# A graph layer on one core: who loads the FFN units, when rows are normalised, and how far apart one-hot columns lie

### Which function is being tuned?

```python
xn = layernorm(x)
z  = einsum('ni,hif->nhf', xn, W)                 # 4 heads of 256
e  = leaky_relu((z*a_l).sum(-1)[src] + (z*a_r).sum(-1)[dst], 0.2)
alpha = softmax of e over the edges of one dst
x = x + segment_sum(alpha * z[src], dst) + linear_attention(xn, w_qkv) @ w_o
# FFN with ternary weights and 8-bit activations
w_scale = mean(abs(weight))                       # over all of weight
q_w = sign(weight) * (abs(weight) > 0.5 * w_scale)
x = x + (clip(round(layernorm(x) / i_scale)) @ q_w.T) * w_scale * i_scale + bias
```

### Which lines change?

In words: SyncE loads weight units only; ScalarE issues the load of FFN unit u + 2 after its own sum of unit u. ScalarE normalises a row tile in one pass with a scale and a bias, for which VectorE makes one more product; roots are taken a tile ahead, and the first four weight splits come after the third tile. The running count moves behind the tiles in VectorE's queue, the two total matmuls behind z's step 1, the unit columns behind the routing one-hots, the sum 835 ahead of `take_z(0)`. The one-hots lie in groups of two. Unit columns are loaded into registers one step later, and TensorE's steps after the counts wait for one copied bank at a time. Cut:

```diff
-    BATCH = 8
+    BATCH, TWO = 8, 2
+    BG = BATCH // TWO
-        route_p = at("route_p", [P, RSLOTS, 2, 128, 4], f16, AREA + 24064)
+        route_p = at("route_p", [P, RSLOTS, BG, 128, TWO], f16, AREA + 24064)
...
-        count_iota = at("count_iota", [128, SPART, 4], f16, HOME)
+        count_iota = at("count_iota", [128, SPART, TWO], f16, HOME)
...
-            for k in range(KT - 1):
-
-                sp.wait_ge(w_ready, k + 1)
-                sp.dma_start(w_raw[:, k % QUAD, :], weights[QUAD + k]).then_inc(raw_in[k % QUAD], 16)
-                for s in range(2):
-                    sp.wait_ge(f_abs, 2 * k + s + 1)
-                    sp.dma_start(f_raw[:, s, :], ffn_weights[2 * k + 2 + s]).then_inc(f_in[s], 16)
...
-            with sp.Fori(KT // QUAD + 1, QA) as q:
+            with sp.Fori(1, QA) as q:
                 load_quad(q)
...
             def row(t):
+                if t >= 2:
+                    act.wait_ge(row_t, 2 * (t - 1))
+                act.wait_ge(ln_r, 5 * (t + 1))
+                act.activation(rows[:, t % 2, :], x_sb[:, t, :], ACT.Identity, bias=ln[:, t, 8:9], scale=ln[:, t, 6:7])\
+                   .then_inc(row_ready, 1)
+
+            def root(t):
                 act.wait_ge(ln_s, 5 * t + 5)
                 act.activation(ln[:, t, 1:2], ln[:, t, 0:1], ACT.Sqrt).then_inc(ln_std, 1)
-                if t >= 2:
-                    act.wait_ge(row_t, 2 * (t - 1))
-                act.activation(rows[:, t % 2, :], x_sb[:, t, :], ACT.Identity, bias=ln[:, t, 7:8]).then_inc(row_mid, 1)
-                act.wait_ge(row_mid, t + 1)
-                act.wait_ge(ln_r, 4 * (t + 1))
-                act.activation(rows[:, t % 2, :], rows[:, t % 2, :], ACT.Identity, scale=ln[:, t, 6:7])\
-                   .then_inc(row_ready, 1)
...
                                accum_out=abs_sum[:, u:u + 1]).then_inc(f_abs, 1)
+                if u + 2 < NU:
+                    act.wait_ge(f_abs, u + 1)
+                    act.dma_start(f_raw[:, u % 2, :], ffn_weights[u + 2]).then_inc(f_in[u % 2], 16)
-            row(0)
-            row(1)
+            root(0)
+            root(1)
             for t in range(NT):
+                row(t)
+                if t + 2 < NT:
+                    root(t + 2)
                 split_rows(t)
-                if t == 0:
+                if t == 2:
                     for s in range(QUAD):
                         act.wait_ge(raw_in[s], 16)
                         hi_unit(s)
-                if t + 2 < NT:
-                    row(t + 2)
...
+
+            def row_sums():
                 dve.wait_ge(edge, 10)
                 dve.tensor_tensor_scan(upto[:, 1:], member[:], member[:], 0.0, ALU.add, ALU.max).then_inc(edge, 1)
...
-                    return t[:, BATCH * i:BATCH * (i + 1)].rearrange("p (g o t) -> p g o t", o=1, t=4).broadcast_to([P, 2, n, 4])
+                    return t[:, BATCH * i:BATCH * (i + 1)].rearrange("p (g o t) -> p g o t", o=1, t=TWO).broadcast_to([P, BG, n, TWO])
...
+                dve.wait_ge(ln_r, 5 * t + 4)
+                dve.tensor_tensor(ln[:, t, 8:9], ln[:, t, 7:8], ln[:, t, 6:7], ALU.mult).then_inc(ln_r, 1)
...
+            row_sums()
             codes()
             places()
-            unit_columns()
             dve.wait_ge(row_t, 2 * NT)
             dve.sem_inc(z_used, NT)
             dve.wait_ge(edge, 15)
+            dve.wait_ge(ranked, 13)
             for i in range(NROUTE):
                 route_onehots(i)
+            unit_columns()
             decode()
...
-            take_z(0)
             dve.wait_ge(f_abs, NU)
             dve.reduce_sum(abs_sum[:, NU:NU + 1], abs_sum[:, :NU], axis=AX.X).then_inc(fscale, 1)
+            take_z(0)
...
-                    g, t = j // 4, j % 4
+                    g, t = j // TWO, j % TWO
...
-            pe.wait_ge(masks, 1)
-            pe.matmul(ps[:P, 7, :NB], below[:], row_tot[:], start=True, stop=True)
-            pe.matmul(ps[:P, 7, NB:2 * NB], ones_h[:], row_tot[:], start=True, stop=True).then_inc(totals, 1)
...
                         pe.wait_ge(bank_free, (ci - 1) * NT + (nt + 1))
+                        if not isinstance(ci, int):
+                            pe.wait_ge(count_out, nt + 1)
...
                 step(0, k, k + 1, k % QUAD)
+                if k == 1:
+                    pe.wait_ge(masks, 1)
+                    pe.matmul(ps[:P, 7, :NB], below[:], row_tot[:], start=True, stop=True)
+                    pe.matmul(ps[:P, 7, NB:2 * NB], ones_h[:], row_tot[:], start=True, stop=True).then_inc(totals, 1)
...
                     route(NROUTE - 1)
+                elif k == 1:
                     pe.wait_ge(cols_ready, 1)
...
-                unit_at += load_units(k)
+                if k > 0:
+                    unit_at += load_units(k - 1)
...
-                    slot, g, t = i // BATCH % OHSLOTS, i % BATCH // 4, i % 4
+                    slot, g, t = i // BATCH % OHSLOTS, i % BATCH // TWO, i % TWO
...
-                    if g == 0:
-                        pe.wait_ge(count_out, NT)
```

More of the change, by code:

```diff
@@ L101, in gps_layer @@
         unit_t = at("unit_t", [P, 4, UPAD], f32, AREA + 23136)
-        route_p = at("route_p", [P, RSLOTS, 2, 128, 4], f16, AREA + 24064)
-        route_c = at("route_c", [P, RSLOTS, 2, TILES, 4], f16, AREA + 32256)
+        route_p = at("route_p", [P, RSLOTS, BG, 128, TWO], f16, AREA + 24064)
+        route_c = at("route_c", [P, RSLOTS, BG, TILES, TWO], f16, AREA + 32256)
         alr = at("alr", [P, 2, D], f32, TERN)
         HOME = AREA + 61568
-        count_iota = at("count_iota", [128, SPART, 4], f16, HOME)
+        count_iota = at("count_iota", [128, SPART, TWO], f16, HOME)
         unit_col = at("unit_col", [P, UPAD], i32, HOME + 1696)
@@ L114, in gps_layer @@
         OH_AT = [AREA + 40960 + 5376 * i for i in range(3)] + [CNT + 5376 * i for i in range(3)] + [GAT + 4224]
-        onehot_d = [at(f"onehot_d{i}", [128, 2, P, 4], f16, o) for i, o in enumerate(OH_AT)]
-        onehot_s = [at(f"onehot_s{i}", [128, 2, SPART, 4], f16, o + 2016) for i, o in enumerate(OH_AT)]
+        onehot_d = [at(f"onehot_d{i}", [128, BG, P, TWO], f16, o) for i, o in enumerate(OH_AT)]
+        onehot_s = [at(f"onehot_s{i}", [128, BG, SPART, TWO], f16, o + 2016) for i, o in enumerate(OH_AT)]
         wo_hi = at("wo_hi", [128, KT, D], f32r, AREA)
@@ L337, in _ @@
                                pattern=[[-1, 128]], channel_multiplier=1).then_inc(consts, 1)
-            pool.iota(count_iota[:], [[1, SPART], [0, 4]], base=0, channel_multiplier=0,
+            pool.iota(count_iota[:], [[1, SPART], [0, TWO]], base=0, channel_multiplier=0,
                       allow_small_or_imprecise_dtypes=True).then_inc(consts, 1)
@@ L730, in count_onehots @@
             def count_onehots(i):
-                slot, g = i % OHSLOTS, min(BATCH, TILES - BATCH * i) // 4
+                slot, g = i % OHSLOTS, min(BATCH, TILES - BATCH * i) // TWO
                 if i >= OHSLOTS:
@@ L736, in of @@
                 def of(t, n):
[L737 removed]
+                    return t[:, BATCH * i:BATCH * i + TWO * g].rearrange("p (g o t) -> p g o t", o=1, t=TWO).broadcast_to([128, g, n, TWO])
                 def counted(n):
[L740 removed]
+                    return count_iota[:, :n, :].rearrange("p (o n) t -> p o n t", o=1).broadcast_to([128, g, n, TWO])
                 dve.tensor_tensor(onehot_d[slot][:, :g], counted(P), of(slot_d, P), ALU.is_equal).then_inc(oh_ready, 1)
@@ L759, in root @@
                 for i in range(4):
-                    rstd_step(i, ln[:, t, :], ln_r, 4 * t)
+                    rstd_step(i, ln[:, t, :], ln_r, 5 * t)
+                dve.wait_ge(ln_r, 5 * t + 4)
+                dve.tensor_tensor(ln[:, t, 8:9], ln[:, t, 7:8], ln[:, t, 6:7], ALU.mult).then_inc(ln_r, 1)
             def split_lo(t):
@@ L774, in _ @@
             root(1)
+            statistics(3)
             split_lo(0)
-            for t in range(1, NT):
-                if t + 2 < NT:
-                    statistics(t + 2)
-                if t + 1 < NT:
-                    root(t + 1)
-                split_lo(t)
+            root(2)
+            statistics(4)
+            split_lo(1)
+            root(3)
+            split_lo(2)
+            root(4)
+            split_lo(3)
+            split_lo(4)
+            row_sums()
             codes()
             places()
-            unit_columns()
             dve.wait_ge(row_t, 2 * NT)
@@ L1215, in _ @@
             for u in range(UNITS):
-                if u % ULOAD == 0 and u // ULOAD >= KT:
+                if u % ULOAD == 0 and u // ULOAD >= KT - 1:
                     unit_at += load_units(u // ULOAD)
```

6 lines of the change are left out of this document (1 added, 5 removed).

### What does the profiler show before the change?

How to read it: one execution, slowest core, us unless ns; L and a number is a source line. 1 busy time by engine, 2 the same in 40 slices (tenths; PEclk the granted TensorE clock), 3 DMA queues, 4 the chain that set the end, 5 groups by cost and what they waited for, 6 DMA issues and landing times.

```text
span 476.7 us, 7532 instructions
## 1 busy us (share of the span) xinstructions
PE 428.1 (90%) x2498; PEld 365.5 (77%) x2498; DVE 329.5 (69%) x835; ACT 182.7 (38%) x320; POOL 128.3 (27%) x98
## 2 busy tenths in 40 slices
PE   2359993997979999989999999999999999999896
PEld 1247882875978888777888877799999988888664
DVE  7769970799881677997145789834655648798873
ACT  1772324513122447444334744443442222111161
POOL 4301212531002322222222221226777200023300
PEclk9999995997998999999999999999999999999999
DMA  8802445321000221111123111124665001120024
GB/s 213 249 0 67 133 133 160 102 70 43 23 0 23 66 62 51 44 46 34 34 49 83 44 44 44 44 76 146 181 197 176 23 0 45 45 88 0 1 87 130
DMA packets 19206, 36.46 MB, mean 76 GB/s; under 512 B 2593, under 2 KB 2843, under 8 KB 19054
## 3 DMA queue, kind: packets, MB, share of 16 engines
q1 hardware_dynamic: 19179, 36.11, 25.5%
HBM read 33.54 MB, written 2.56 MB: 76 GB/s over the span
## 4 chain that ended last, share of the span: by engine, by line
PE 62%; issue 16%; DVE 13%; ACT 3%; POOL 3%; DMA 2%; DVEq 0%; POOLq 0%; ACTq 0%; SPq 0%
PE ps L1126 15%; PE ps L1127 15%; PE ps L1128 15%; PE ps L1222 4%; PE ps L1411 4%; DVE junk L801 3%; POOL w_lo L345 2%; PE ps L1243 2%; PE ps L1298 2%; DMA w_raw<-in_weights 2%; DVE exp_a L889 2%; DVE score L870 2%; DVE k_sb L859 1%; PE ps L1281 1%; ACT k_sb L470 1%
## 5 line engine op out<-in xcount | busy, mean ns | idle before, releaser
L345 POOL TENSOR_TENSOR w_lo<-w_raw,w_hi 128x512 fp32r<-128x512 f32 x52 | 73.0, 1407 | 239.0 <-ACT w_hi L378 239.0
L1126 PE MATMUL ps<-w_hi,act_hi 128*125 128x512 f32 x240 | 101.0, 421 | 10.8 <-ACT tmp L438 8.3
L1127 PE MATMUL ps<-w_lo,act_hi 128*125 128x512 f32 x240 | 97.9, 408 | 0.0
L1128 PE MATMUL ps<-w_hi,act_lo 128*125 128x512 f32 x240 | 97.4, 406 | 0.0
L378 ACT ACTIVATE w_hi<-w_raw 128x512 fp32r<-128x512 f32 x52 | 32.5, 631 | 91.4 <-PE ps L1128 63.9
L1126 PEld LDWEIGHTS ps<-w_hi,act_hi 128*125 128x125 f32 x240 | 46.8, 195 | 21.7 <-POOL w_lo L345 8.5
L1128 PEld LDWEIGHTS ps<-w_hi,act_lo 128*125 128x125 f32 x240 | 46.5, 194 | 12.1
L1127 PEld LDWEIGHTS ps<-w_lo,act_hi 128*125 128x125 f32 x240 | 46.7, 195 | 10.3
L1126 PE MATMUL ps<-act_hi,w_hi 128*128 128x312 f32 (+1 forms) x128 | 39.7, 310 | 0.0
L1127 PE MATMUL ps<-act_lo,w_hi 128*128 128x312 f32 (+1 forms) x128 | 39.1, 306 | 0.0
L1128 PE MATMUL ps<-act_hi,w_lo 128*128 128x312 f32 (+1 forms) x128 | 39.1, 306 | 0.0
(11 more groups left out here) (193 smaller groups left out, 876.2 us busy)
## 6 DMA issues: line engine op xcount, KB each, us to landing
w_raw<-in_weights SPq DMA_DIRECT2D x80, 256.0 KB, 2.7
f_raw<-in_ffn_weights SPq DMA_DIRECT2D x32, 256.0 KB, 2.8
x_sb<-in_x SPq DMA_DIRECT2D x5, 448.0 KB
out<-x_sb SPq DMA_DIRECT2D x9, 224.0 KB
alr<-in_a_lr SPq DMA_DIRECT2D x1, 896.0 KB
bias_sb<-in_bias SPq DMA_DIRECT2D x1, 448.0 KB
x_sb<-in_x SPq DMA_DIRECT2D x5, 52.0 KB
out<-x_sb SPq DMA_DIRECT2D x9, 26.0 KB
```

What stands on the lines that cost most here:

```text
L345: pool.tensor_tensor(w_lo[:, s, :], w_raw[:, s, :], w_hi[:, s, :].bitcast(f32), ALU.subtract).then_inc(w_ready, 1)
L1126: pe.matmul(dst, a[0], b[0], start=first, stop=False)
L1127: pe.matmul(dst, a[0], b[1], start=False, stop=False)
L1128: return pe.matmul(dst, a[1], b[0], start=False, stop=last)
```

### How long did it take before?

| | |
|---|---|
| median of 3 runs (lowest to highest) | 481.43 us (479.5 to 481.97) |
| the profiled execution's own time | 478.53 us |
| its span, first to last instruction | 476.7 us |
| TensorE busy | 428.1 us (90%) |
| VectorE busy | 329.5 us (69%) |
| ScalarE busy | 182.7 us (38%) |
| GpSimd busy | 128.3 us (27%) |
| chain that ended last, by engine | PE 62%, issue 16%, DVE 13%, ACT 3%, POOL 3%, DMA 2% |

### What was expected?

TensorE, busy 90%, was taken as the bound, with time winnable only where it stands or works slowly. Decode 13.9, counting 8.3 and count copies 1.7 sum to 23.9: 481.4 - 23.9 = 457.5 us, range 449 to 468.

### What happened to the run time?

Faster: a run takes 4.7% less time than it did.

The kernel after takes **457.95 us** (median of four runs, 454.96 to 460.2) where the kernel before, run beside it, takes 480.47: a ratio of 0.9529 (95% interval 0.9461 to 0.9597). Forecast were 457.5, and 449 to 468. The profiled execution of the kernel after has a span of 458.3 and took 460.2, the slowest of its four; "again" is a second profiled execution, with a span of 454.3 and 456.19. A stand is a stretch in which an engine has nothing to do and waits.

A forecast was written before the change was run, and what follows sets the result against it.

The forecast's parts named there:

- the rows: Row tiles before z: one ScalarE pass, scan and totals moved behind the tiles; z starts 3.5 us earlier (bounds 1 and 4.3).
- The decode: VectorE's decode after the routing one-hots comes at about 72.4 instead of 86.33, 13.9 us earlier (11 to 15.7).
- The FFN part: FFN loads issued by ScalarE, 3.8 us a round: bank copies in time, TensorE's 8.25 us wait between z's chunks goes.
- VectorE's chain: VectorE from decode to scale stays 30.3 us, ending at 102.7; it is late next, TensorE standing over 5 us.
- Counting: From the scale to the end of the counting matmuls: 14.9 us instead of 23.2, so 8.3 less.
- The interleave part: One-hots in runs of two: TensorE's matmul time halves, but not below 0.106 us; VectorE's rate does not change.
- Copies of the counts: TensorE's step after counting waits for one copied bank (0.5 us) instead of five (2.2): 1.7 less.
- the bank copies: ScalarE's copies between z's first and second column chunk: the slow-clock stretch behind TensorE's wait there cost 1.4 us.
- Rival one: The counting matmuls' pitch does not fall with closer columns: 467.5 us, chance 14%.
- two (ScalarE's own issues): ScalarE's own FFN load issues become the wait, making z's bank copies late: 461 to 467 us, chance 10%.
- three: VectorE falls to half rate on one-hots in runs of two: 490.6 us, slower than before, chance 7%.

The follow-up runs named there:

- a_wait5: Kernel after with TensorE waiting for all five first bank copies of the counts ahead of its step: 461.69 us, ratio 0.9632 to the kernel before.
- x_scale: Kernel after with VectorE's scale ahead of four batches of counting one-hots and the diagonals behind the last batch: 455.72 us, ratio 0.9504 to the kernel before.
- a_rows: Kernel after with two-pass rows, the sort's scan and row totals in front, total matmuls ahead of the transposes: 457.86 us, ratio 0.9538 to the kernel before.
- b_two: Kernel before with only the one-hots' interleave changed, to groups of two: 469.55 us, ratio 0.9807 to the kernel before.
- a_four: Kernel after with the one-hots interleaved by four again: 468.76 us, ratio 0.9776 to the kernel before.
- b_two_act: Kernel before with only the interleave by two and the FFN loads issued from ScalarE's queue: 458.33 us, ratio 0.9541 to the kernel before.
- a_one: Kernel after with one-hots not interleaved, TensorE's columns adjacent and VectorE's compared value repeated innermost: 492.32 us, ratio 1.027 to the kernel before (two executions).

### Why was the prediction right?

The mechanism holds but for the rows: who waits for whom came as forecast. That the time is right to half a microsecond is luck, since sizes were off on both sides and nearly cancel. Of the 21.85 at the transposes:

- **The decode**: forecast 13.9, measured 10.7 (bounds 11 to 15.7, so just outside them). The FFN part did what it should: the copies at 67.60, no wait. What was mis-sized is VectorE's way to the decode. The totals came at 41.04 in place of 40.3, with the late edges of this execution (40.2 to 40.3 in a_wait5 and x_scale). The places took 8.52 in place of 7.2, mostly since one of their instructions, 0.17 before, takes 1.31 beside a split of GpSimd. The ten batches took 23.0 in place of 20.9, since five instructions were delayed by 1.1 beside GpSimd's splits and before it were three; the unit columns took 3.03 in place of 4.1, since none of theirs was caught. That is 0.74 + 1.32 + 2.1 - 1.07 = 3.1 of the 3.2 missing. The sum had taken over the delays of the kernel before, though GpSimd's splits fall at other times now. The instruction of the places, and one of the batches, with the splits beside them:

```profile
41.74 1.29 POOL L337 TENSOR_TENSOR w_lo<-w_raw,w_hi 128x512 fp32r<-128x512 f32 x1 [2.08 <-ACT w_hi L370]
...
60.81 1.62 POOL L337 TENSOR_TENSOR w_lo<-w_raw,w_hi 128x512 fp32r<-128x512 f32 x1 [4.78 <-ACT w_hi L370]
```

```profile
41.76 1.31 DVE L660 TENSOR_TENSOR bucket<-bucket 125x15 f32<-125x15 f32 x1
...
57.65 0.60 DVE L711 TENSOR_TENSOR route_c<-count_iota,edge_c 125x864 f16<-125x864 f16 x1
...
61.18 1.71 DVE L711 TENSOR_TENSOR route_c<-count_iota,edge_c 125x864 f16<-125x864 f16 x1
```

- **The rows**: the forecast of z's start, 3.5 earlier, holds on the mean of the profiled executions: 35.6 in five with the old order, 32.1 in nine with the new. The half as long iota that the sum took up to give more did not come: it took 2.40 in place of 1.87. That the new order would be worth something did not hold (a_rows).
- **VectorE's chain**: forecast 30.3, measured 31.3, with eight instructions delayed by 1.1 where before it were seven; it is what is late next, with a stand of 8.31 (over 5 forecast).
- **Counting**: forecast 8.3, measured 7.84 from the scale to the end. The interleave part was right for both engines: half the pitch for TensorE (0.10 in b_two against 0.19 in a_four, a little under the floor of 0.106 that was taken), no change for VectorE (0.67 and 1.02), then VectorE's supply as the limit.
- **Copies of the counts**: forecast 1.7, measured 4.27. This term was mis-sized: the shorter wait is 1.77, but 2.50 more come from the granted clock behind it (0.72 before, 1.00 after). a_wait5, which undoes the edit, brings back 1.50 of them at 0.81; b_two_act, which never had it, has 2.55 at 0.71. The same effect was counted at the bank copies (1.4) and was missed here.

10.72 - 0.98 + 7.84 + 4.27 = 21.85, against 13.9 + 8.3 + 1.7 = 23.9: the decode and the chain fell 4.2 short and the counting 0.5, the counts' copies gave 2.6 more. By the medians the gain is 22.5. Rival one (pitch unchanged) is out by a_four, two (ScalarE's own issues) by 69.29 without a wait: the loads land 3.3 after their issue, where 2.7 was taken, and the rounds of 3.5 to 4.7 were still enough; three by 0.67, with a_one as its price.

### What carries over to other kernels?

Give each engine's operand the layout that its own rate wants: here a run of two f16 values serves VectorE (runs of one do not) and TensorE (runs of four do not). Where one engine stands for another, price the removal by what lies behind the stand: quicker routing was worth nothing while the stand was there, and two edits brought 22 together and 9.3 and 8.5 alone. A stand of TensorE can cost its length and then a slow stretch behind it (here 2.43 and then 1.5 to 2.5 more, but nothing more after 0.66), so count both. A faster queue also moves what runs beside it: here GpSimd's splits came upon other instructions of VectorE, at 1.1 each. And where two chains meet, look which one comes last before starting the other one earlier.

### What did the runs show of the hardware?

- TensorE reading f16 columns 8 bytes apart: 108 count matmuls in 20.44 (a_four), 0.19 each; 4 bytes apart: 80 in 7.83 (b_two) and 32 in 3.23 (x_scale), 0.10 each. In the kernel after the 108 take 12.36, with a half-clock start and waits for VectorE's batches in it. 2 bytes apart is no faster: eight routing matmuls in 0.56 (a_one) against 0.57.
- A VectorE operation of one element, 0.16 elsewhere, took 2.35 us while GpSimd added two tensors; another took 2.42 and ended with GpSimd's iota beside it. The Trainium skill ("SBUF — State Buffer", section "SBUF: two separate sides") tells of a port pair of the two that one instruction holds to its end; the first case agrees with it.
- GpSimd's iota took 2.40 for 418 elements in runs of two, 1.87 for 836 in runs of four (a_four) and 1.70 for 209 in runs of one (a_one), so the count of elements does not price it.
- After stands of 8.31 (0.50 over 107 to 113) and of 2.45 (0.81 for 8.5 us in a_wait5) the granted clock was low; after 1.65 (1.00 over 100.39 to 103.62 in x_scale) and after 0.66 it was 1.00.
